# A two-layer gated cross-attention and expert kernel: exponentials by bank, first queries packed on TensorE, transfers reordered

**Profile.** One profiled execution on the slowest core, in us unless ns is written; L12 is line 12 of the kernel. 1 busy time (PEld: TensorE's weight loads), 2 busy tenths in 40 slices (PEclk: granted clock), 3 DMA queues, 4 the chain that ended last, 5 costly groups with the idle time before them and its releaser, 6 DMA issues.

```text
span 473.1 us, 6970 instructions
## 1 busy us (share of the span) xinstructions
PE 372.5 (79%) x2596; PEld 311.5 (66%) x2596; DVE 285.3 (60%) x554; ACT 233.2 (49%) x408; POOL 143.4 (30%) x140
## 2 busy tenths in 40 slices
PE   0747673699999999999983377758897788999996
PEld 0525562699889898898982245436564446788985
DVE  3997874257558595664621645736765325678871
ACT  1755411457666666765544341325647641555651
POOL 2043315220536547214056000000002102556664
PEclk9886557689999999999996587959999969999998
DMA  8970601304573846689995359993101010000000
GB/s 254 389 278 3 211 0 48 119 24 147 140 244 57 243 150 159 203 262 116 131 234 98 94 103 182 130 121 26 52 5 51 7 42 1 0 12 22 15 24 22
DMA packets 52843, 52.28 MB, mean 111 GB/s; under 512 B 20564, under 2 KB 45446, under 8 KB 52808
## 3 DMA queue, kind: packets, MB, share of 16 engines
q1 hardware_dynamic: 49096, 47.10, 39.4%
q0 software_dynamic: 3712, 4.72, 5.7%
HBM read 40.43 MB, written 11.25 MB: 109 GB/s over the span
## 4 chain that ended last, share of the span: by engine, by line
PE 48%; DVE 19%; DMA 13%; ACT 6%; issue 6%; POOL 4%; SPq 2%; POOLq 0%; DVEq 0%; ACTq 0%
DMA residual_rows<-W,SM 4%; PE PS L1722 4%; PE PS L1724 4%; PE PS L1723 4%; PE PS L1930 3%; PE PS L1898 3%; PE PS L1864 3%; DMA q_packed<-max_rows 3%; PE PS L1741 2%; PE PS L1884 2%; ACT W L1034 2%; PE PS L1743 2%; PE PS L1742 2%; PE PS L1848 2%; DMA W<-in_ctx_dram 2%
## 5 line engine op out<-in xcount | busy, mean ns | idle before, releaser
L1722 PE MATMUL PS<-xT_high,w_high 128*128 128x288 f32 x224 | 67.8, 303 | 4.8 <-DVE SCR L1327 3.3
L1724 PE MATMUL PS<-xT_high,w_low 128*128 128x288 f32 x224 | 67.7, 302 | 0.0
L1723 PE MATMUL PS<-xT_low,w_high 128*128 128x288 f32 x224 | 67.5, 301 | 0.0
L711 POOL DMA_INDIRECT residual_rows<-W,SM x24 | 39.4, 1640 | 83.3 <-ACT W L933 61.4
L1327 DVE TENSOR_TENSOR SCR<-SCR,PS 128x288 f32<-128x288 f32 x56 | 25.3, 452 | 55.4 <-PE PS L1724 47.3
L1228 DVE TENSOR_TENSOR w_low<-W,w_high 128x896 fp32r<-128x896 f32 x48 | 55.3, 1160 | 0.0
L1449 DVE TENSOR_REDUCE SM<-PS 128x4 f32<-128x1024 f32 x32 | 38.5, 1220 | 27.6 <-PE PS L1864 27.6
L1722 PEld LDWEIGHTS PS<-xT_high,w_high 128*128 128x128 f32 x224 | 43.7, 195 | 5.2 <-DVE SCR L1327 3.5
L1034 ACT ACTIVATE W<-PS 128x1024 f32<-128x1024 f32 x32 | 32.8, 1024 | 28.8 <-PE PS L1884 28.7
L860 ACT ACTIVATE w_high<-W 128x896 fp32r<-128x896 f32 x48 | 45.0, 946 | 0.0
L913 ACT ACTIVATE SCR<-PS 128x288 f32<-128x288 f32 x56 | 23.1, 412 | 42.1 <-PE PS L1724 41.6
(11 more groups left out here) (274 smaller groups left out, 850.3 us busy)
## 6 DMA issues: line engine op xcount, KB each, us to landing
W<-in_L_ffn_w_dram SPq DMA_DIRECT2D x24, 896.0 KB, 8.3
k_packed<-key_parts SPq DMA_DIRECT2D x6, 512.0 KB
q_packed<-query_parts SPq DMA_DIRECT2D x12, 128.0 KB, 4.7
q_packed<-query_parts SPq DMA_DIRECT2D x6, 256.0 KB, 9.1
SCR<-inverses SPq DMA_DIRECT2D x12, 128.0 KB, 2.9
X<-in_x_dram SPq DMA_DIRECT2D x2, 512.0 KB, 4.2
W<-in_ctx_dram SPq DMA_DIRECT2D x1, 1024.0 KB, 9.0
residual_rows<-X SPq DMA_DIRECT2D x1, 1024.0 KB, 4.5
```

What stands on the lines that cost most here:

```text
L711: nc.gpsimd.indirect_dma_start(ACC_d[:, :], bass.IndirectOffsetOnAxis(ap=sc_i[0:n, col:col + 1], axis=0), ys[e % 2][0:n, c, :], None, comp ...
L1722: nc.tensor.matmul(dst, hi[:, block], xT_hi[e % 2][:, k, :], start=(k == 0), stop=False)
L1723: nc.tensor.matmul(dst, hi[:, block], xT_lo[e % 2][:, k, :], start=False, stop=False)
L1724: last = nc.tensor.matmul(dst, lo[:, block], xT_hi[e % 2][:, k, :], start=False, stop=(k == KD - 1))
```

**Timings so far.**

| what | us |
|---|---|
| median of 3 runs | 472.06 |
| the profiled execution's own time | 474.87 |
| its span in the profile | 473.1 |
| TensorE busy (share of the span) | 372.5 (79%) |
| VectorE busy | 285.3 (60%) |
| ScalarE busy | 233.2 (49%) |
| GpSimd busy | 143.4 (30%) |
| last three weighed expert results on ScalarE | 247.7 to 248.9 |
| X loaded back, first issue | 261.9 |
| first scores of the second attention | 286.5 |
| first transposed scores | 313.1 |
| last product with the values begins | 383.0 |

**Computes.**

```python
x = x + tanh(g_xattn[0]) * L0_xattn(layernorm(x), ctx)       # fp8 quantize, dequantize, product
x = x + tanh(g_ffn[0])   * L0_ffn(layernorm(x), ...)         # 8 experts, top 2, silu(x w1) * (x w3) @ w2
x = x + tanh(g_xattn[1]) * L1_xattn(layernorm(x), ctx, mask) # below
x = x + tanh(g_ffn[1])   * L1_ffn(layernorm(x), ...)         # top 4 of 64 arrows, rank 16

def L1_xattn(h, memory, mask):
    x = rmsnorm(h) * norm_w
    q, k, v = x @ wq.T, memory @ wk.T, memory @ wv.T         # 16 heads of 16
    attn = softmax(where(mask, q @ k.T * 0.25, -inf))
    return sigmoid(x @ wg.T) * ((attn @ v) @ wo.T)
```

**Patch.**

- The exponential of a pair of heads is two, one for each bank; TensorE's transposed scores wait for one bank each, with the scores of the pair ahead between them. The product with the values is issued in halves, the output product in quarters. The maxima run 5 pairs ahead instead of 4. The repeated score matmuls (`score_groups`) are gone.
- The queries of batch 0 are packed by matmuls with a selection matrix (`pick`) and copies on ScalarE and VectorE, and not through memory. The other chunks are stored and packed through memory; the packing of the last one is issued after the maximum rows of batch 0.
- The key packing is issued after the load of expert 5, and not after that of expert 7.
- GpSimd's `prepare` runs before the scatters of expert 6, and not before those of expert 7.
- The last batch's square root, normalised tiles and their transposes stand behind its exponentials.

```diff
-AHEAD = 4
+AHEAD = 5
-X3_BANK, Q_BANK = [0, 2, 0], [4, 6, 2]
+X3_BANK, Q_BANK = [0, 2, 0], [4, 6, 6]
+PICK = 14 * HD
-def score_groups(b, hp):
-    return (3, 2 + hp % 2, 2 - hp % 2)[b]
-MAP_STEPS = {(B - 2, 5): 4, (B - 2, 6): 5, (B - 2, 7): 6, (B - 1, 1): 7, (B - 1, 2): 8}
+MAP_STEPS = {(B - 2, 5): 4, (B - 2, 6): 5, (B - 2, 7): 6, (B - 1, 4): 7, (B - 1, 5): 8}
+OUT_STEPS = {(2, 0): (0,), (2, 1): (1,), (2, 2): (2, 3), (3, 1): (0,), (3, 2): (1, 2), (3, 3): (3,)}
...
 # SyncE
+            def pack_keys():
+                sp.wait_ge(s_kpart, KD)
+                for j in range(2):
+                    sp.dma_start(KP_d[j].rearrange("(c p) t -> p c t", p=P), k_halves[j]).then_inc(s_kpst, 16)
+                sp.wait_ge(s_kpst, 32)
+                sp.wait_ge(s_kvst, 48)
+                for n, j in enumerate(K_PART):
+                    for i in range(2):
+                        sp.dma_start(rows_of(Kp, i, n * HD, (n + 1) * HD), KP_d[j].rearrange("(h i d) t -> i d h t", i=2, d=HD)[i]).then_inc(s_kp, 16)
...
             for e in range(RAW, E_N):
                 sp.wait_ge(s_dn, JF * (e - RAW + 1))
                 load_expert(e)
-            sp.wait_ge(s_kpart, KD)
...
+                if e == RAW + KD:
+                    pack_keys()
...
+            store_queries(1, CHUNKS[1])
+            pack_queries(1, CHUNKS[1])
+            store_queries(2, CHUNKS[2])
...
             max_rows(0)
+            pack_queries(2, CHUNKS[2])
 # GpSimd
             for e in range(E_N):
-                if e == E_N - 1:
+                if e == E_N - 2:
                     prepare()
 # ScalarE
+            def first_queries(n, half):
+                act.wait_ge(s_fqp, n + 1)
+                rows = slice(half * ROW_HALF, half * ROW_HALF + ROWS_QK)
+                nc.scalar.activation(Qp[rows, 2 * n:2 * n + 2, 0:S], psum[4 + n % 2][rows, :].rearrange("p (h t) -> p h t", h=2), ACT.Copy).then_inc(s_fq0, 1)
...
-                    act.wait_ge(s_ST, g + 1)
...
-                    nc.scalar.activation(probs[hp % 4].rearrange("p g m l -> p (g m l)"), PS[:, 2 * BANK:4 * BANK], ACT.Exp).then_inc(s_pt, 1)
+                    for i in range(2):
+                        act.wait_ge(s_ST, 2 * g + i + 1)
+                        nc.scalar.activation(probs[hp % 4][:, i, :, :].rearrange("p m l -> p (m l)"), psum[2 + i], ACT.Exp).then_inc(s_pt, 1)
...
-                    if b == B - 1 and hp == 5:
-                        root(8, EARLY)
                 if b == B - 1:
+                    root(8, EARLY)
+                    copy_chunk(b, 3, u)
...
 # TensorE
+            def first_queries(n):
+                if n >= 2:
+                    pe.wait_ge(s_fq0, n - 1)
+                    pe.wait_ge(s_fq1, n - 1)
+                for hp in (2 * n, 2 * n + 1):
+                    c = hp // NC
+                    for k in range(4):
+                        h, at = (2 * hp + k // 2) % (P // HD), (6 - 2 * k) * HD
+                        last = nc.tensor.matmul(psum[4 + n % 2][:, (hp % 2) * S:(hp % 2 + 1) * S], pick[:, h, at:at + P],
+                                                q_parts[:, k % 2, c * B * S:c * B * S + S], start=(k == 0), stop=(k == 3))
+                last.then_inc(s_fqp, 1)
...
-            def scores_T(b, hp):
+            def scores_T(b, hp, i):
...
-                    pe.wait_ge(s_pt, g)
+                    pe.wait_ge(s_pt, 2 * g - 1 + i)
+                rows = slice(i * ROW_HALF, i * ROW_HALF + ROWS_ST)
                 for m in range(TB):
-                    for i in range(2):
-                        rows = slice(i * ROW_HALF, i * ROW_HALF + ROWS_ST)
...
-                    scores_T(b, hp)
+                    scores_T(b, hp, 0)
...
-                        scores(*pair_ahead(b, hp), score_groups(b, hp))
-                    if ahead and hp == AHEAD:
+                        scores(*pair_ahead(b, hp))
+                    scores_T(b, hp, 1)
+                    if hp >= 2:
+                        pv(b, hp // 2 - 1, hp % 2)
+                    elif b:
+                        pv(b - 1, 3, hp % 2)
+                    for quarter in OUT_STEPS.get((b, hp), ()):
+                        out_product(b - 2, u, quarter)
```

More of the change, by code:

```diff
@@ L77, in pair_ahead @@
 def pair_ahead(b, hp):
-    return (b + 1, AHEAD + hp) if hp < NP - AHEAD else (b + 2, hp - AHEAD)
+    return (b + 1, AHEAD + hp) if hp < NP - AHEAD else (b + 2, hp - (NP - AHEAD))
 def pair_banks(b, hp):
-    return (4 if b else 2) * (hp % 2)
+    return 4 * (hp % 2) if b else 2 * (1 - hp % 2)
 def max_bank(b):
@@ L249, in flamingo @@
         a_raw = probs_w[:, 0:JA * D].rearrange("p (j d) -> p j d", j=JA)
+        pick = float32r("pick", post["highs"][0] - 2 * 1024, PICK * P // HD).rearrange("p (h w) -> p h w", w=PICK)
         q_at = post["highs"][0]
@@ L558, in _, with store_queries @@
                 sp.dma_start(rows_of(Qp, i, ROWS_QK, ROWS_S), ROW_d[1:2, :].unsqueeze(1).to_broadcast([1, NP, B * S])).then_inc(s_kp, 16)
-            for h, tiles in enumerate(CHUNKS):
+            def store_queries(h, tiles):
                 part = slice(tiles[0] * P, (tiles[-1] + 1) * P)
@@ L564, in _, with pack_queries @@
                     sp.dma_start(QP_d[j].rearrange("(c p) t -> p c t", p=P)[:, :, part], q_halves[j][:, :, part]).then_inc(s_qst[h], 16)
+            def pack_queries(h, tiles):
+                part = slice(tiles[0] * P, (tiles[-1] + 1) * P)
                 sp.wait_ge(s_qst[h], 32)
@@ L995, in _, with copy_x3T, query_high @@
             root_rms(5, FIRST)
-            for i, tiles in enumerate(CHUNKS):
+            def copy_x3T(i):
+                tiles = CHUNKS[i]
                 at, n = tiles[0] * P, len(tiles) * P
                 for k in range(KD):
-                    act.wait_ge(s_x3T, 2 * i + k + 1)
+                    act.wait_ge(s_x3T, KD * i + k + 1)
                     nc.scalar.activation(x3T[:, k, at:at + n], psum[X3_BANK[i] + k][:, 0:n], ACT.Copy,
                                          scale=nw[:, k:k + 1]).then_inc(s_x3Tc, 1)
[L1003 to L1009, removed]
+            def query_high(i, c):
+                tiles = CHUNKS[i]
+                at, n = tiles[0] * P, len(tiles) * P
+                act.wait_ge(s_q, KD * i + c + 1)
+                nc.scalar.activation(q_parts[:, 0, c * B * S + at:c * B * S + at + n], psum[Q_BANK[i] + c][:, 0:n], ACT.Copy, scale=ATT_SCALE).then_inc(s_qh, 1)
+            def first_queries(n, half):
+                act.wait_ge(s_fqp, n + 1)
+                rows = slice(half * ROW_HALF, half * ROW_HALF + ROWS_QK)
+                nc.scalar.activation(Qp[rows, 2 * n:2 * n + 2, 0:S], psum[4 + n % 2][rows, :].rearrange("p (h t) -> p h t", h=2), ACT.Copy).then_inc(s_fq0, 1)
+            copy_x3T(0)
+            root(6, OTHERS)
+            root_rms(7, OTHERS)
+            for c in range(KD):
+                query_high(0, c)
+            copy_x3T(1)
+            for c in range(KD):
+                query_high(1, c)
+            first_queries(0, 0)
+            first_queries(1, 0)
+            copy_x3T(2)
+            for c in range(KD):
+                first_queries(2 + c, 0)
+                first_queries(2 + c, 1)
+                query_high(2, c)
             for n in range(4):
@@ L1030, in exps @@
                     g = b * 8 + hp
-                    act.wait_ge(s_ST, g + 1)
-                    if hp % 2 == 0 and (not isinstance(b, int) or g >= 4):
+                    if hp % 2 == 0 and g >= 4:
                         act.wait_ge(s_PV, b * 4 + hp // 2 - 1)
-                    nc.scalar.activation(probs[hp % 4].rearrange("p g m l -> p (g m l)"), PS[:, 2 * BANK:4 * BANK], ACT.Exp).then_inc(s_pt, 1)
-                    if hp == 0 and b:
+                    for i in range(2):
+                        act.wait_ge(s_ST, 2 * g + i + 1)
+                        nc.scalar.activation(probs[hp % 4][:, i, :, :].rearrange("p m l -> p (m l)"), psum[2 + i], ACT.Exp).then_inc(s_pt, 1)
+                    if hp == 1 and b:
                         copy_chunk(b - 1, 3, 1 - u)
-                    if hp % 2 == 0 and hp:
+                    if hp % 2 and hp > 1:
                         copy_chunk(b, hp // 2 - 1, u)
@@ L1411, in map_weights @@
                 nc.vector.scalar_tensor_tensor(prep_lo[n], prep_view[n](psum[map_bank(n)]), prep_scale[n], prep_dst[n].bitcast(F32), ALU.mult, ALU.subtract).then_inc(s_prepc, 1)
+            v.wait_ge(s_dn, JF * (E_N - 1))
+            nc.vector.memset(pick.bitcast(F32), 0.0).then_inc(s_pick, 1)
+            v.wait_ge(s_pick, 1)
+            nc.vector.tensor_copy(pick[:, :, 6 * HD:8 * HD].rearrange("p h (r d) -> p h r d", d=HD),
+                                  ident[:, :].rearrange("p (h d) -> p h d", d=HD).unsqueeze(2).to_broadcast([P, P // HD, 2, HD])).then_inc(s_pick, 1)
             for n in range(MAPS_EARLY):
@@ L1424, in _, with query_low, first_queries_high_rows @@
             both_norms(7, OTHERS)
-            for tiles in CHUNKS[1:]:
```

(156 more changed lines are left out.)

4 lines of the change are left out of this document (3 added, 1 removed).

**Effect.** Change in run time: +5.7%.

The changed kernel takes 499.74 us (median of 4 runs, 497.94 to 501.18), the kernel before, timed beside it, 472.75 us: a ratio of 1.0572 (95% interval 1.0520 to 1.0624), some 27 us slower. The profiled execution took 501.18 us, with a span of 499.4 us.

The account below looks back on a forecast made before the run. Bound by a serial run of expert loop, last scatters, queries and second attention: 472 + 22 - 6 - 6 - 13 = 469 us. With the stall perhaps partly hidden, it said 468, range 450 to 483.

Parts of the forecast that it names:

- expert 6's weights late: Expert loop: key packing ahead of the loads lands expert 6 near 213 us, wanted near 188; stall about +22 us.
- last scatters earlier: After the expert loop: scatters started at 254.1 us with data ready at 248.9; earlier loads give -6 us.
- queries and maximum rows: Before attention: maximum-row transfer took 8.18 us behind the last query chunk; with first queries packed by TensorE, -6 us.
- second attention: Second attention: 32 pairs at about 1.65 us instead of 2.0, and a table load saved; -13 us.
- the size of the packing: Key packing before expert 6's load: estimated 22 to 28 us, from issue at 209.9 and issuer held until 232 and beyond.
- the order in one queue: Expert loop: key packing stands ahead of experts 6 and 7 in one queue, so the load due at 172.0 must wait.
- that of the pace: Attention: each pair waits for a 1.03 us exponential; one per bank lets TensorE refill; about 2.0 us becomes about 1.65.
- its way to slower: Attention gives back only 4 us through dearer exponentials and a lower TensorE clock, stall whole: 480 us; no separate chance.
- dearer exponentials: Attention, part of the way to slower: two exponentials cost more than one; no separate size.

**Why the prediction was wrong: the stall was half as large again, and the attention gave nothing back.**

The forecast was 468 us (450 to 483), a loss of 22 us and gains of 25; 499.74 was measured, against 472.75 for the kernel before. That a loss would come from the move of the key packing was right; its size, and the gain that was to pay for it, were not. By the two profiles the terms are, in us:

| term | forecast | measured | how |
|---|---|---|---|
| expert 6's weights late | +22 | +33.0 | last results of the experts on ScalarE at 248.9 before, 281.9 after |
| last scatters earlier | -6 | -5.2 | last results to the loading back of X: 13.0 before, 7.8 after |
| queries and maximum rows | -6 | -3.8 | loading back of X to the first exponential: 52.0 before, 48.3 after |
| second attention | -13 | +2.4 | first exponential to the routed map's first products: 78.8 (to 392.7) before, 81.2 (to 419.15) after |

**The main cause.** The key packing, moved ahead of the loads of experts 6 and 7, delays the weights of expert 6; ScalarE stood 34.7 us for them, in its program order, and TensorE behind it. Three runs show it. The move made alone in the kernel before gave 504.34 us, 30.6 us over it, with a wait of 34.0 us. The changed kernel with the packing and GpSimd's preparation put back took 468.52 us, 0.9906 of the kernel before (0.9869 to 0.9943). And with the packing put back, but 3 MB carried at its new place over 128 partitions instead of 16, the wait was 10.4 us and the time 480.9.

**The step that failed on the stall** is the size of the packing, taken as 22 to 28 us from how long SyncE was held before, and what follows it. It filled the DMA engines for 32 us at 136 GB/s (176 to 208 us). The kernel before had shown that rate: 127 GB/s at a full share of the engines from 210 to 240 us. The stores ahead of it, put at 9 us without a row, took 6.6. Then expert 6 took another 14 us, while its 2.7 MB and expert 7's came in together at 335 GB/s: it was there at 221.5 us, and the forecast had it near 213. ScalarE's last work before the wait ended at 186.8. Nothing of its 34.7 us was made up, where the forecast took off some 3: the last results moved by 33.0 us although the changed run had been 2.1 us ahead at the load of expert 5 (149.4 against 151.5).

**The reason given for the stall, the order in one queue, was at most a small part of it.** With the packing issued from ScalarE's own queue, and the load of expert 6 issued ahead of it, that load still was not complete until 215.9 us (221.5 in the changed kernel), and the kernel took 496.66. The engines are what is short, and the shape of the transfers is why: over 128 partitions the wait fell from 34.7 to 10.4 us. The Trainium skill, "SBUF — State Buffer", section "Door 1: The DMA port swizzle", says that a transfer's rate depends on how many of 16 ports its partitions reach: partitions 0 to 15 reach 4, with some 109 GB/s, and all 128 reach 16. By that page 3 MB would take an estimated 29 us on one such group. The traces agree: 32 us and 136 GB/s for all traffic during the packing, 337 GB/s over 128 partitions. The six packing transfers write six different groups of 16 partitions, and here they were no faster together than that. The Trainium skill, "DMA: Bandwidth & Descriptors", section "Back-pressure in remote DMA", says of transfers between cores that "stalled writes stall the source SDMA engine's other queues too". The run with two queues shows a wait of 19.8 us that fits this on one core.

**The attention.** The forecast put 32 pairs at 1.65 us instead of 2.0, because TensorE would fill one bank while ScalarE reads the other, and priced that with a saved table load at -13. It came to +2.4: batches 0 and 1 took 22.7 and 16.6 us against 16.9 and 15.4 before, batch 2 about the same (17.2 against 17.4), and only batch 3 and what follows it got shorter (24.7 against 29.0), where one of two table loads is gone. With the packing put back, the attention gained 1.7 us. The step that failed is that of the pace: it took the exponential as what every pair waits for, at the clock of the kernel before. The windows of the changed kernel (batch 1 is the third, batch 2 the last) and of the kernel before (batch 1 is the last) show the clock; the columns are window and length, busy us of matmuls, weight loads, VectorE, ScalarE and GpSimd, granted clock (1.00 is 2.4 GHz), DMA share and GB/s:

```profile
344.00:350.00 6.00, 2.73 (x18) 1.28 (x18) 1.23 (x1) 1.37 (x3) 0.00 (x0) 0.50 1.34 136
350.00:360.60 10.60, 9.52 (x73) 5.32 (x72) 5.73 (x6) 5.11 (x10) 0.00 (x0) 0.50 0.73 66
360.60:377.30 16.70, 16.70 (x133) 8.52 (x132) 10.86 (x13) 10.09 (x21) 0.61 (x1) 0.56 0.15 37
377.30:394.40 17.10, 15.99 (x142) 9.23 (x143) 8.97 (x15) 11.24 (x24) 1.88 (x2) 1.00 0.13 36
```

```profile
313.00:318.00 5.00, 4.92 (x40) 4.27 (x44) 2.11 (x2) 2.30 (x3) 0.00 (x0) 0.50 1.48 114
318.00:323.00 5.00, 4.59 (x64) 2.84 (x56) 2.87 (x4) 2.88 (x4) 0.00 (x0) 0.87 1.03 84
323.00:331.00 8.00, 6.68 (x98) 4.79 (x93) 5.46 (x7) 4.32 (x7) 0.00 (x0) 1.00 0.02 4
331.00:346.00 15.00, 12.63 (x178) 8.81 (x170) 10.74 (x14) 9.59 (x12) 0.61 (x1) 1.00 0.15 43
```

Before, the clock was back at 2.4 GHz within 10 us of the first transposed scores; after, it stayed at 1.2 GHz until near the end of batch 1, with TensorE busy for 16.70 of 16.70 us in that batch, at 2.1 us a pair. The forecast had this as its way to slower, a lower clock without the repeated matmuls, but priced it at 9 us, beside a stall left whole. The other half of that way, dearer exponentials, was small: two took 1.08 us, where the one over both banks took 1.02.

The clock is not the whole story. Putting all the repeats back on top of the 468.52 us kernel brought the clock back sooner and still made it 472.71. With matmuls repeated only in the waits, two pairs went at 1.37 us each, but batch 1 began at the same time (326.3 against 326.2), since its maximum rows were held in SyncE's queue behind the last query chunk and the routed map's weights; the kernel took 468.70 us. Part of this the change made itself: with the last query chunk put behind the first maximum rows, TensorE's wait of 5.3 us for those rows at the start of batch 0 is gone, but it waited 3.8 us for the chunk in the middle of that batch. And in batch 2, where the clock was 1.00 before and after, only 0.2 us were gained. TensorE was busy there for 15.99 of 17.10 us, and the chain of waits that ended last runs through its output products, the sums and their inverses to the maximum rows of batch 3, which SyncE issued only behind the inverses (389.8 us; they landed at 393.8). Almost none of that chain is an exponential. So the clock, TensorE's own work and SyncE's queue each set a part of the pace, and taking one away showed another. What the attention gains when both the clock and the queue are put right was not tried.

The scatters (-5.2 for -6) were sized well and for the reason given, earlier loads: with the packing alone moved they started right behind the results too. The queries and maximum rows (-3.8 for -6) had the right sign, but part of that gain was paid back by the wait for the last query chunk.

**What to carry to other kernels.**

Before a transfer is moved into a stretch with loads that others wait for, price it by its shape and not by its bytes alone: the rows of the old place already show its rate (some 130 GB/s at a full share of the engines), and a second queue does not help if the engines are what is full. Count the slack of the load it meets from the consumer's program order, here ScalarE's first split of the next weights into a high and a low part, and not from the matmul that needs them. Where a chain alternates between two engines, read the granted clock beside the pace of a step before shortening the other engine's part, and look behind the first limit for the next one, here a queue whose transfers start the next batch.

**What the runs showed of the hardware that was not expected.**

- Transfers that write 16 partitions each held all 16 DMA engines at a share of 1.04 while all traffic was 136 GB/s; with the same bytes sent over 128 partitions it was 337 GB/s.
- That also slowed a load on another issuer's queue which had been issued 3 us earlier: it was not complete until 215.9 us, some 42 us after its last part was issued, where the parts of these loads took a median of 6.5 us before.
- TensorE showed no idle time at all through batch 1 (busy 16.70 of 16.70 us) and ran at 1.2 GHz for most of it (granted clock 0.56 over the batch), so a full row of busy time does not mean a full clock.
